# Attention stage of a fused layer: queries kept in rows, turned and stacked by DMA, output product two tiles behind

## What was changed

- q is projected into row layout (128 rows x 512). ScalarE writes its high half twice, VectorE the low half once, beside a quarter of zeros, so that every head has 128 columns (high, high, low, zeros). Two transposing DMAs per tile, of eight heads each, turn it into `queries`, 96 useful rows per head. The keys are stacked to match (high, low, high) once, by DMA. A score is then one product per head instead of three per group of four heads.
- The two transposing DMAs of x per tile become one of twice the width, and the factor X_SCALE is folded into the layer norm.
- The output product runs two tiles behind, not one; the order of the steps changes on all engines, and `w_out` moves from VectorE to GpSimd.
- The first and last steps have their own order; SyncE's step begins with the loads and has the weight's low half last.

```diff
-Q_JOB, OT_JOB, WO_JOB = range(3)
+Q_JOB, WO_JOB, OT_JOB = range(3)
+PLACES = ("h", "h", "l")
+STACK = len(PLACES) * DH
+KEYS_STACKED = 4 * len(PLACES) * 16
...
+        keys = sb("keys", [STACK, 4, GROUPS * BATCH * KEYS], F16)
+        q_row = sb("q_row", [P, HEADS * P], F16)
+        q_parts = q_row[:].rearrange("p (h s d) -> p h s d", s=P // DH, d=DH)
+        queries = sb("queries", [P, HEADS, P], F16)
...
+        def stack_keys(eng, place, heads):
+            half = kTl if place == 1 else kTh
+            for i in heads:
+                eng.dma_start(keys[place * DH:(place + 1) * DH, i, :], half[i * DH:(i + 1) * DH, :]).then_inc(keys_stacked, 16)
...   SyncE
             def turn_x(t):
                 sp.wait_ge(q_ps, t)
-                sp.wait_ge(xT_hi, t + 1)
-                sp.dma_start_transpose(by_chunk(xTh[:]), x_h).then_inc(x_turned, 16)
                 sp.wait_ge(xT_lo, t + 1)
-                sp.dma_start_transpose(by_chunk(xTl[:]), x_l).then_inc(x_turned, 16)
+                sp.dma_start_transpose(by_chunk(xT[:].rearrange("p s n -> p (s n)")), K["zTh"][:].rearrange("p s n -> p (s n)")).then_inc(x_turned, 16)
+            def turn_q(t):
+                sp.wait_ge(q_lo, t + 1)
+                for h in range(2):
+                    wait_past(sp, scores, 2 * t - 1 + h)
+                    heads = slice(h * HEADS // 2, (h + 1) * HEADS // 2)
+                    sp.dma_start_transpose(queries[:, heads, :], q_row[:, heads.start * P:heads.stop * P]).then_inc(q_turned[h], 16)
...
-            for t in range(TILES):
+            for t in range(1, TILES):
                 if t + 3 < TILES:
                     load(t + 3)
-                if t == 0:
-                    turn_x(2)
-                turn_weight(t)
-                if 0 < t < TILES - 2:
+                turn_weight_high(t)
+                if t + 2 < TILES:
                     turn_x(t + 2)
+                if t + 1 < TILES:
+                    turn_q(t + 1)
...
+                turn_weight_low(t)
...   ScalarE
             def q_high(t, a, r):
                 act.wait_ge(q_ps, t + 1)
-                nc.scalar.activation(qTh[:, a, :], ring[r][:], ACT.Copy, scale=Q_FACTOR).then_inc(q_hi, 1)
+                if is_tile(t, 0):
+                    act.wait_ge(zeroed, 1)
+                else:
+                    act.wait_ge(q_turned[1], 16 * t)
...
+                nc.scalar.activation(q_parts[:, :, 0:2, :], by_head(ring[r]).unsqueeze(2).broadcast_to([P, HEADS, 2, DH]),
+                                     ACT.Copy, scale=Q_FACTOR).then_inc(q_hi, 1)
...   VectorE
             def x_row_low(t, a):
                 dve.wait_ge(xT_hi, t + 1)
-                if not is_tile(t, 2):
-                    dve.wait_ge(x_turned, TURNED * (t - 2))
-                nc.vector.scalar_tensor_tensor(out=x_l, in0=xn[:, a, :], scalar=X_SCALE, in1=x_h,
-                                               op0=ALU.mult, op1=ALU.subtract).then_inc(xT_lo, 1)
+                nc.vector.tensor_tensor(x_l, xn[:, a, :], x_h, ALU.subtract).then_inc(xT_lo, 1)
             def q_low(t, a, r):
                 dve.wait_ge(q_hi, t + 1)
-                nc.vector.scalar_tensor_tensor(out=qTl[:, a, :], in0=ring[r][:], scalar=Q_FACTOR, in1=qTh[:, a, :],
+                nc.vector.scalar_tensor_tensor(out=q_parts[:, :, 2, :], in0=by_head(ring[r]), scalar=Q_FACTOR, in1=q_parts[:, :, 0, :],
                                                op0=ALU.mult, op1=ALU.subtract).then_inc(q_lo, 1)
...   VectorE's step after
+                p_low(t - 1, 1)
                 softmax_max(t, 0)
                 softmax_shift(t, 0)
+                sum_inverse(t - 1)
+                normalise(t - 1)
+                if ahead(t, 2):
+                    x_row_low(t + 2, a)
+                if past(t, 2):
+                    o_low(t - 2, slot(1 - a, OT_JOB))
+                softmax_max(t, 1)
                 q_low(t + 1, 1 - a, slot(a, Q_JOB))
                 softmax_shift(t, 1)
                 p_low(t, 0)
+                weight_low(t)
+                weight_amax(t + 2, a, j + 1)
+                weight_scale(t + 2)
+                weight_inverse(t + 2, a)
...   TensorE
+            def project_q(r, at=slice(0, D)):
+                n = 0
+                for c in range(KC):
+                    for x, w in ((xTh, Wqh), (xTl, Wqh), (xTh, Wql)):
+                        last = nc.tensor.matmul(ring[r][:, at], x[:, c * P:(c + 1) * P], w[:, c, at],
+                                                start=(n == 0), stop=(n == 3 * KC - 1))
             def score(t, a, h, b):
-                pe.wait_ge(q_lo, t + 1)
+                pe.wait_ge(q_turned[h], 16 * (t + 1))
...
-                    nc.tensor.matmul(s, qTh[:, a, at], Kh[:, b, g, :], start=True, stop=False)
-                    nc.tensor.matmul(s, qTh[:, a, at], Kl[:, b, g, :], start=False, stop=False)
-                    last = nc.tensor.matmul(s, qTl[:, a, at], Kh[:, b, g, :], start=False, stop=True)
+                for g in (2 * h, 2 * h + 1):
+                    for i in range(4):
+                        key0 = (BATCH * g + b) * KEYS
+                        last = nc.tensor.matmul(score_ps[:, g % 2, i * KEYS:(i + 1) * KEYS], queries[0:STACK, 4 * g + i, :],
+                                                keys[:, i, key0:key0 + KEYS], start=True, stop=True)
...   TensorE's step after
                 score(t, a, 0, b)
+                values(t - 1, 1, b_before)
+                pe.wait_ge(x_turned, 16 * t)
+                if past(t, 3):
+                    pe.wait_ge(gated_done, t - 2)
+                project_q(slot(a, Q_JOB))
                 score(t, a, 1, b)
                 p_transpose(t, 0)
+                if past(t, 2):
+                    project_o(t - 2, slot(a, WO_JOB))
                 p_transpose(t, 1)
                 values(t, 0, b)
+                pe.wait_ge(q_lo, t + 2)
+                o_transpose(t - 1, slot(a, OT_JOB))
```

More of the change, by code:

```diff
@@ L68, in pair @@
         emit(2 * j + 1, 1, j)
-    pair(0)
-    with eng.Fori(1, PAIRS - tail) as j:
+    for j in range(head):
+        pair(j)
+    with eng.Fori(head, PAIRS - tail) as j:
         pair(j)
@@ L161, in attention @@
         xn, squares = sb("xn", [P, 2, D]), sb("x_squares", [P, D], BF16)
-        xTh, xTl = sb("xTh", [P, KC * P], F16), sb("xTl", [P, KC * P], F16)
-        (x_h, w_h), (x_l, w_l) = ((K[n][:, 0, :], K[n][:, 1, :]) for n in ("zTh", "zTl"))
-        qTh, qTl = sb("qTh", [P, 2, GROUPS * P], F16), sb("qTl", [P, 2, GROUPS * P], F16)
+        xT = sb("xT", [P, 2, KC * P], F16)
+        xTh, xTl = xT[:, 0, :], xT[:, 1, :]
+        (x_h, x_l), (w_h, w_l) = ((K[n][:, 0, :], K[n][:, 1, :]) for n in ("zTh", "zTl"))
+        x_share, x_eps = sb("x_share", [P, 1]), sb("x_eps", [P, 1])
         neg_max = sb("neg_max", [P, 2, 8])
@@ L180, in attention @@
         Z_JOB = TILES
-        last_amax, last_scale, last_inv, last_out = (sb(n, [P, WBLK]) for n in ("last_amax", "last_scale", "last_inv", "last_out"))
+        last_amax, last_size, last_inv, last_out = (sb(n, [P, WBLK]) for n in ("last_amax", "last_scale", "last_inv", "last_out"))
         last_x, last_abs = xn[:, 0, :], xn[:, 1, :]
@@ L209, in attention @@
         key_context_h, key_context_l = (F[:, 13 * D:13 * D + KC * BATCH * KEYS].rearrange("p (c b k) -> p c b k", c=KC, b=BATCH) for F in (Fh, Fl))
+        kTh, kTl = (F[:, 16 * D:16 * D + GROUPS * BATCH * KEYS] for F in (Fh, Fl))
         gates_in, gates_tanh = sb("gates_in", [P, 2]), sb("gates_tanh", [P, 2])
         ident_in, ctx_in, small_in, mask_in = sem("ident_in"), sem("ctx_in"), sem("small_in"), sem("mask_in")
-        raw_in = {n: [sem(f"raw_in_{n}{i}") for i in range(2)] for n in names}
+        raw_in = {n: [sem(f"raw_in_{n}{i}") for i in range(2 if n in "kq" else 1)] for n in names}
         x_in = [sem(f"x_in{i}") for i in range(2)]
         unit_in = [sem(f"unit_in{i}") for i in range(2)]
-        eps_set, padded, zeroed = sem("eps_set"), sem("padded"), sem("zeroed")
+        eps_set, zeroed = sem("eps_set"), sem("zeroed")
         split_hi = {n: sem(f"split_hi_{n}") for n in names}
@@ L230, in attention @@
         q_ps, q_hi, q_lo = sem("q_ps"), sem("q_hi"), sem("q_lo")
+        q_turned = [sem(f"q_turned{h}") for h in range(2)]
         scores, max_done, shifted, exped = sem("scores"), sem("max_done"), sem("shifted"), sem("exped")
@@ L245, in attention, with by_head @@
         block = ctx.enter_context(nc.Block())
+        def by_head(ap):
+            return ap[:].rearrange("p (h d) -> p h d", d=DH)
         def tile(t):
@@ L365, in weight_divide, with weight_round @@
                 nc.gpsimd.tensor_tensor(blocks(w_x[:]), blocks(w_raw[:, a, :]), block_scalars(w_inv[:], WBLK), ALU.mult).then_inc(w_x_done, 1)
-            def weight_round(u, a, mean_of=None):
+                nc.gpsimd.tensor_scalar(w_out[:, a, :], w_scale[:], X_SCALE if is_tile(u, Z_JOB) else W_SCALE, None,
+                                        ALU.mult).then_inc(w_out_done, 1)
```

(238 more changed lines are left out.)

113 lines of the change are left out of this document (50 added, 63 removed).

## What the kernel has to compute

```python
xn = layernorm(x)                                # (2, 2048, 512)
q = shape(xn @ Wq) * 32 ** -0.5                  # 16 heads of 32
k, v = shape(ctx @ Wk), shape(ctx @ Wv)          # 77 keys
scores = einsum('bhqd,bhkd->bhqk', q, k) + (1 - mask) * finfo.min
attn = softmax(scores)
x = x + tanh(g_xattn) * (einsum('bhqk,bhkd->bhqd', attn, v) @ Wo)
z = fp4_quant_dequant(layernorm(x))              # blocks of 16 along the last axis
w_gate, w_up, w_down = (fp4_quant_dequant(w) for w in (w_gate, w_up, w_down))
h = silu(z @ w_gate.T) * (z @ w_up.T)
x = x + tanh(g_ffn) * (fp4_quant_dequant(h) @ w_down.T)
```

## The kernel as it stood

| | before |
|---|---|
| median time | 1091.09 us |
| profiled execution, its own time | 1091.52 us |
| its span | 1089.7 us |
| mean granted TensorE clock | 0.991 |
| TensorE (PE) busy | 1034.8 us (95%) |
| VectorE (DVE) busy | 905.2 us (83%) |
| ScalarE (ACT) busy | 531.0 us (49%) |
| GpSimd (POOL) busy | 470.8 us (43%) |

### One profiled run, no edit

How to read it: one execution, slowest core, us unless ns; L and a number is a source line. 1 busy time by engine, 2 the same in 40 slices (tenths; PEclk the granted TensorE clock), 3 DMA queues, 4 the chain that set the end, 5 groups by cost and what they waited for, 6 DMA issues and landing times.

```text
span 1089.7 us, 21399 instructions
## 1 busy us (share of the span) xinstructions
PE 1034.8 (95%) x7384; PEld 603.3 (55%) x7384; DVE 905.2 (83%) x1591; ACT 531.0 (49%) x961; POOL 470.8 (43%) x625
## 2 busy tenths in 40 slices
PE   3789999999999787999999999999999999999998
PEld 3677777777777543444444444444444444444444
DVE  6888988988989758787888788788878887887867
ACT  5678787787787443343333334333433333343221
POOL 4478878878778522222233233223222232332120
PEclk9999999999999998999999999999999999999999
DMA  6263443553433102223223222322232232223214
GB/s 220 58 108 88 116 105 88 111 104 96 109 88 82 30 10 46 47 55 66 63 46 70 57 56 46 72 65 46 57 66 60 46 72 58 52 46 72 65 37 83
DMA packets 211667, 77.97 MB, mean 72 GB/s; under 512 B 195739, under 2 KB 198043, under 8 KB 211637
## 3 DMA queue, kind: packets, MB, share of 16 engines
q1 hardware_dynamic: 210917, 77.49, 32.1%
q10 hardware_dynamic: 720, 0.09, 0.1%
HBM read 21.71 MB, written 8.39 MB: 28 GB/s over the span
## 4 chain that ended last, share of the span: by engine, by line
PE 60%; DVE 1%; ACT 1%; POOL 1%; issue 0%; DMA 0%; SPq 0%; ACTq 0%; DVEq 0%; POOLq 0%
PE down_ps L1611 20%; PE gate_ps L1588 20%; PE up_ps L1588 20%; PE late_ps L1628 1%; DMA hTl<-h_l 0%; DVE h_neg L1427 0%; ACT squares L1273 0%; ACT z L1279 0%; DVE z_x L1383 0%; DVE h_x L1421 0%; POOL f_rstd L1220 0%; ACT h_h L1308 0%; ACT row L1269 0%; DVE z_amax L1369 0%; SPq L1174 0%
## 5 line engine op out<-in xcount | busy, mean ns | idle before, releaser
L1233 POOL TENSOR_TENSOR h_q<-h_neg,h_nscale 128x768 f32<-128x768 f32 (+1 forms) x62 | 99.8, 1609 | 323.3 <-DVE h_neg L1427 323.3
L1588 PE MATMUL gate_ps<-Fh,zTh 128*128 128x512 f16 (+1 forms) x384 | 139.3, 363 | 3.4 <-ACT silu L1296 2.3
L1588 PE MATMUL up_ps<-Fh,zTh 128*128 128x512 f16 (+1 forms) x384 | 139.4, 363 | 2.1 <-DVE h L1404 2.1
L1296 ACT ACTIVATE silu<-gate_ps 128x512 f32<-128x512 f32 (+1 forms) x96 | 53.5, 557 | 178.4 <-PE gate_ps L1588 178.2
L1588 PE MATMUL gate_ps<-Fh,zTl 128*128 128x512 f16 (+1 forms) x384 | 139.4, 363 | 0.0
L1588 PE MATMUL gate_ps<-Fl,zTh 128*128 128x512 f16 (+1 forms) x384 | 139.4, 363 | 0.0
L1588 PE MATMUL up_ps<-Fl,zTh 128*128 128x512 f16 (+1 forms) x384 | 139.4, 363 | 0.0
L1588 PE MATMUL up_ps<-Fh,zTl 128*128 128x512 f16 (+1 forms) x384 | 139.3, 363 | 0.0
L1404 DVE SCALAR_TENSOR_TENSOR h<-up_ps,silu 128x512 f32<-128x512 f32 (+1 forms) x96 | 62.1, 646 | 87.3 <-PE up_ps L1588 86.4
L1611 PE MATMUL down_ps<-Fh,hTh 128*128 128x512 f16 x341 | 130.0, 381 | 4.1 <-DMA hTl<-h_l 4.1
L1611 PE MATMUL down_ps<-Fl,hTh 128*128 128x512 f16 x341 | 130.0, 381 | 0.0
(11 more groups left out here) (223 smaller groups left out, 2702.1 us busy)
## 6 DMA issues: line engine op xcount, KB each, us to landing
w_raw<-in_units SPq DMA_DIRECT2D x33, 256.0 KB, 2.6
X<-in_x SPq DMA_DIRECT2D x32, 256.0 KB, 3.1
out_x<-X SPq DMA_DIRECT2D x32, 256.0 KB, 2.3
X<-in_Wk SPq DMA_DIRECT2D x2, 512.0 KB, 8.0
X<-in_Wq SPq DMA_DIRECT2D x2, 512.0 KB, 9.5
X<-in_Wv SPq DMA_DIRECT2D x1, 1024.0 KB, 10.5
X<-in_Wo SPq DMA_DIRECT2D x1, 1024.0 KB, 11.1
hTh<-h_h SPq DMA_TRANSPOSE x34, 3.7
```

Of the source, the lines that this page charges most:

```text
L1233: nc.gpsimd.tensor_tensor(blocks(h_q[:, halves[i]]), blocks(h_neg[:, halves[i]]), block_scalars(h_nscale[:, half_blocks[i]], half_blocks[i ...
L1296: nc.scalar.activation(silu[:, i, 0:width(c)], gate_ps[i][:, 0:width(c)], ACT.Silu, scale=1 / (X_SCALE * W_SCALE)).then_inc(S["silu"], 1)
L1588: last = nc.tensor.matmul(dst[:, 0:width(c)].rearrange("p (u n) -> p u n", n=P), x[:, a, at], w[:, units + first:units + first + count, k, :],
```

## Forecast, written ahead of the run

TensorE was taken to set the pace, VectorE close behind; 18.6 us from the steps plus about a microsecond at the start, less 2 to 3 us at the end, gave about 17 us: 1074 us, range 1060 to 1093 us.

## Measured

The kernel now needs 1.2% less time.

| | before | after |
|---|---|---|
| median time | 1091.38 us (4 runs) | 1078.08 us (4 runs, 1077.52 to 1080.76) |
| ratio after / before | | 0.9884, 95% interval 0.9865 to 0.9902 |
| span of the profiled execution | 1089.7 us | 1076.1 us |
| TensorE (PE) busy | 1034.8 us | 1008.0 us |
| VectorE (DVE) busy | 905.2 us | 909.7 us |

The change gains 13.3 us, and by the last row all of it before the FFN stage.

What follows compares the result with a forecast made beforehand.

Steps and rivals of the forecast that it cites:

- 17 us were forecast: Whole kernel: 18.6 us from the steps, about a microsecond gained at the start, 2 to 3 us lost at the end.
- TensorE sets the pace before the change: Attention stage: TensorE, busy 48.5 of 50 us, sets the 10.4 us tile; VectorE follows at about 9.3 us per tile.
- The scores were to fall from 1.56 to 0.7 us per tile: Scores on TensorE: sixteen products of 77 columns replace twelve of 308, 0.85 us less per tile.
- VectorE loses about 0.3 us per tile: VectorE's work per tile: about 0.3 us less, by a plain subtract for x and w_out gone.
- The loop through q's copies, its DMA, the scores, the values and the next projection: q's path through its DMA in each step: copy, low half, DMA, scores, values, projection, 9.2 to 10.2 us in all.
- The 0.5 to 1 us set aside for queueing behind x's transpose: q's transposing DMA: perhaps 0.5 to 1 us more behind x's own transpose, on top of 3.2 us.
- A tile was to take 9.8 us, 0.6 us less over 31 steps: Attention steps: 9.8 us per tile instead of about 10.4 us, 18.6 us over 31 steps.
- The start was to gain about a microsecond and the end to lose 2 to 3: Start: sixteen fewer small key operations on each of two engines, less stacking DMAs; end: a second output product left over.

## Review

### Why the prediction was right, and where its reasons were not

The forecast was 1074 us (1060 to 1093), faster; measured were 1078.08 us. Direction and size held, the gain was 13.3 us where 17 us were forecast. Several steps failed, and their errors partly cancelled. That the size held is in part luck: the same reasoning would have forecast the same gain for cheaper scores in the old order, where there was none.

**That TensorE sets the pace before the change was wrong.** It was 97% busy, but with two of the three score products left out in the old order the kernel took 1092.5 us beside 1091.5 us. The pace was a loop: VectorE's low half of the output, the whole output product on TensorE, behind it the transposes of the second half, ScalarE's copy, and seven operations of VectorE up to the next low half. Shortening the output product in that order by a third did gain (1080.1 us beside 1092.7 us).

**The main cause is therefore a pair.** The new order, with the output product two tiles behind, puts slack into that loop (VectorE's low half of the output is ready 0.44 us before the product starts, ScalarE's copy 0.59 us before VectorE takes it up; before, VectorE stood idle 0.8 us for that copy in each tile). The stacked scores make 1.0 us of room on TensorE, which the new order can then use. Each alone brings next to nothing: cheap scores in the old order took 1092.5 us beside 1091.5 us, the new order with its score products issued three times, 0.15 us per tile dearer than the old scores, 1092.9 us beside 1091.5 us (an estimate for exactly the old price, by the 8.6 us that the kernel took less with 0.57 us less of scores, is 1091 us), both together 1078.1 us. The prediction credited the scores alone and gave the order no part. Which of the moves within the new order is needed was not separated, and the new order was measured only together with q's new path.

**The scores were to fall from 1.56 to 0.7 us per tile; that was 0.15 us too cautious.** Eight products of 77 columns take 0.29 us, 0.57 us per tile; 1.0 us is saved.

**That VectorE loses about 0.3 us per tile was wrong in sign.** Its busy time rose from 9.3 to 9.6 us per tile, and it is the fullest engine now (48.5 of 50 us). It does not set the pace alone: with every score product issued twice, 0.57 us more of TensorE per tile, the kernel took 1084.3 us, 6 us more. The plain subtract for x takes 0.84 us on the mean instead of 0.88, and `w_out` is gone, but a 32-element operation now starts beside one of GpSimd's and takes 0.68 us instead of 0.18. Leaving it out gave 1070.3 us, and even then most of its time came back per tile, as the low half of x grew from 0.84 to 1.42 us per tile at its meeting with GpSimd.

**The loop through q's copies, its DMA, the scores, the values and the next projection was to limit a step to 9.2 to 10.2 us; it did not limit.** The terms given for it end at 9.85 us, not at 10.2. As measured it adds up to copy 1.3, low half 0.7, DMA 3.35, scores 0.3, values 0.7, projection 2.6: 8.95 us; in a tile of 9.88 us that leaves 0.9 us, and TensorE waited 0.2 us in 24 tiles for the queries. The 0.5 to 1 us set aside for queueing behind x's transpose did not appear, although the DMA engines' share rose to 0.72.

**A tile was to take 9.8 us, 0.6 us less over 31 steps; 9.88 us is nearly that, by another mechanism.** The gain is 0.48 us per tile. From the fourth tile to the last it adds up to 12.2 us (the first maximum comes 1.67 us earlier, then 13.87); one tile took about 1.3 us of it back, in which ScalarE waited 1.8 us for the DMA of a weight's low half.

**The start was to gain about a microsecond and the end to lose 2 to 3; the start gained 1.7 us, the end cost 0.4.** The start was 6.6 us ahead at the second tile and 1.7 us at the fourth. TensorE stood idle for 3.49 us up to 48.27 us, waiting for `PTl`, which VectorE made only behind the low halves of the values, and then worked at a lower clock. The kernel after, by windows of 5 us, and below it the one window of the kernel before:

```profile
45.00:50.00 5.00, 1.73 (x17) 1.49 (x18) 4.88 (x6) 4.53 (x8) 3.39 (x4) 0.68 0.27 75
50.00:55.00 5.00, 5.00 (x25) 2.24 (x23) 1.69 (x3) 1.62 (x3) 2.21 (x3) 0.64 0.36 87
55.00:60.00 5.00, 2.48 (x23) 2.32 (x21) 4.93 (x9) 3.36 (x7) 2.98 (x6) 0.70 0.82 157
```

```profile
50.00:55.00 5.00, 4.84 (x53) 4.01 (x51) 4.80 (x8) 1.22 (x2) 2.31 (x6) 0.66 0.26 52
```

The last figure but two of a line is the granted clock, as a share of 2.4 GHz: means over windows in which part of the time was spent at the lower level, 1.2 GHz. TensorE was busy for 1.73 of 5 us, and the projection of q behind it ran from 49.48 to 54.12 us, 4.6 us instead of 2.6, with most of its products 0.43 us apart instead of 0.215. The clock stayed below 1.00 in every window up to 70 us (0.84 and 0.77 in the last two). Before, only one window from 45 to 70 us was below 1.00. No run isolates this part. By terms: 1.7 us at the start, 12.2 us in the steps, 0.4 us lost at the end, 13.5 us.

### What to carry to other kernels

A TensorE that is 97% busy need not set the pace: look for the short waits that recur once per step (here VectorE's 0.8 us for a copy, 23 times in 23 tiles) and follow that loop around; only work that lies in it is worth taking out. A cheaper operation and a new order can be worth next to nothing apart and 13 us together, so try all four combinations before crediting one. When VectorE becomes the fullest engine, look at which of its operations start beside GpSimd's; moving one meeting away may only lengthen the next.

### What the runs showed of the hardware

- An operation of VectorE on 128x32 elements, all in SBUF, took 0.18 us with GpSimd idle or almost done and 0.68 us when it started in the middle of a 1.27 us operation of GpSimd; a two-input operation with both inputs in SBUF took between 0.71 and 1.47 us by how much of GpSimd's residual it met.
- Eight products of 96 rows by 77 columns took 0.29 us with a weight load for each, 0.036 us apart.
- A transposing DMA of eight blocks landed after 3.3 us at the median while the DMA engines were 72% busy, and its issue held SyncE's queue for 1.3 us, hardly more than for four blocks (1.2 us).
